# Causal attention: the diagonal mask moved from a product on the scores to a minimum on the probabilities

## The chip, the cores and the metric

The kernel runs on one core of one Trainium2 chip. The metric is the device time of one execution in microseconds (us), the median over the runs. Engines are called by the profile's names: PE is TensorE's matmuls, PEld its weight loads, DVE is VectorE, ACT is ScalarE, POOL is GpSimd, SP issues most DMAs.

## The reference, cut to what matters

One transformer layer on 4096 tokens of 512 features. After a layer norm, one branch is causal attention with 16 heads of 32 features, the other a gated feed-forward net; both are added to the input. What the change touches is this:

```python
scores = jnp.einsum('bhqd,bhkd->bhqk', Q, K) / jnp.sqrt(jnp.asarray(D, Q.dtype))
causal = jnp.tril(jnp.ones((T, T), dtype=bool))
scores = jnp.where(causal, scores, jnp.asarray(-jnp.inf, scores.dtype))
probs = jax.nn.softmax(scores, axis=-1)
return jnp.einsum('bhqk,bhkd->bhqd', probs, V)
```

A key that lies behind the query gets probability zero. Keys and queries are cut into blocks of 128; only blocks on the diagonal hold both kinds.

## The kernel before

The token phase (up to 929 us of the profiled span) makes q, k, v and the feed-forward branch. The attention phase follows. It goes head by head, and a head is a row of 72 **slots**, numbered 0 to 71. Each slot n has one pair of key blocks against a tile of 512 queries (for tile i the pairs of key blocks below it, and then two diagonal pairs). The pairs with a mask, the **diagonal** ones, are slots 0, 1, 4, 5, 10, 11, 18, 19, 28, 29, 40, 41, 54, 55, 70 and 71: always two neighbours, the first 896 columns wide in all, the second 384; every other pair has 1024.

Everything is an order written out by hand, engine by engine, with semaphores between them:

- TensorE in slot n: scores of pair n+1, first key block (`score_step(it, n + 1, 0)`), into one of two PSUM banks; the product of the probabilities of pair n-3 with the values (`product_step`); scores of pair n+1, second key block; then the search batches of this slot (`pe_search`), if it has any.
- ScalarE in slot n: two exponentials (line 1226), one per key block, from the score banks to the f32 buffer `probs`. A score step waits until the exponential two steps back has emptied its bank.
- The product of a pair is done in one of two ways. Where n is a multiple of 3 it is an f32 matmul on `probs` (line 1062, four passes). Elsewhere (`in_halves`) it is three 16-bit passes (line 1074): twice on the upper halves of `probs`, and once on `probs_low`, which GpSimd makes by a subtraction (`low_part`, line 985), for two slots of three.
- The **search** finds, one head ahead, each query's greatest score, which shifts the exponentials. It has 34 **batches** a head, counted here from 0. Most are four matmuls into the four PSUM banks `search` (line 850), and then one `reduce_max` of VectorE over 128x2048 values (line 883). Batches 6 and 29 are two half reductions (line 887), the last four, for diagonal blocks, are one of line 891 and one of line 893. `search` has no second set of banks in the loop: `pe_search` waits for the row maxima of the batch before (`search_used`), and DVE waits for the matmuls (`search_ready`).

Which slot has which batch is decided by `batch_slots`: it gives each slot a length in passes of TensorE (`passes_of`) and spreads the 34 batches evenly over these lengths. The search ahead runs during 15 of the 16 heads; in the last one TensorE and VectorE have the output projection beside the pairs. The first head's own search runs ahead of slot 0. A diagonal pair's mask is two more matmuls of 128 columns behind each of its two score steps (lines 1037 to 1039), which add -1e30 where a key must not be seen; the two go to two halves of the array side by side.

Of the kernel before, what the change touches and what calls it, by code (L numbers as in the profile page):

```python
# [6 lines left out]
F32 = mybir.dt.float32  # L7
# [7 lines left out]
P = 128  # L15
# [14 lines left out]
THRESHOLD = 0.1  # L30
EPS = 1e-5
MASKED = -1e30


LIFT = 18 * math.log(2.0) * math.sqrt(D)
# [14 lines left out]
def token_phase(nc, a, keep, scratch):  # L50
    with ExitStack() as ctx:  # L51
# [135 lines left out]

        @block.gpsimd
        def _(pool):
            for name in ("ident", "ident16", "mask_kq", "mask_qk"):  # L190
                nc.gpsimd.memset(keep[name][:, :], 0.0).then_inc(const_zero, 1)
            pool.wait_ge(const_zero, 4)
            for name in ("ident", "ident16"):
                m = keep[name][:, :]
                nc.gpsimd.affine_select(out=m, in_=m, compare_op=ALU.not_equal, fill=1.0, base=0,
                                        pattern=[[-1, P]], channel_multiplier=1).then_inc(const_done, 1)

            for name, sign in (("mask_kq", 1), ("mask_qk", -1)):
                m = keep[name][:, :]
                nc.gpsimd.affine_select(out=m, in_=m, compare_op=ALU.is_ge, fill=MASKED, base=0,  # L200
                                        pattern=[[sign, P]], channel_multiplier=-sign)\
                    .then_inc(const_done, 1)
            nc.gpsimd.memset(v_rows[:, :, :, 1, :], 1.0).then_inc(const_done, 1)

            pool.wait_ge(peak_ready, 1)
            nc.gpsimd.partition_all_reduce(peak[:, 1, 0:3], peak[:, 0, 0:3], P,
                                           bass.bass_isa.ReduceOp.max).then_inc(peak_all, 1)

            for n in range(1, NPRE, 2):
                pool.wait_ge(slab_cast, n + 1)  # L210
                nc.gpsimd.tensor_copy(slab_target(n), stage8[:, n % 2, :]).then_inc(wide_pool, 1)

                if n == 2 * CC + 1:
                    pool.wait_ge(peak_ready, 2)
                    nc.gpsimd.partition_all_reduce(peak[:, 1, 3:7], peak[:, 0, 3:7], P,
                                                   bass.bass_isa.ReduceOp.max).then_inc(peak_all, 1)
# [425 lines left out]
BATCHES = search_batches()  # L642
NPAIR = len(PAIRS)
NIT = 2 * NPAIR
in_halves = lambda n: n % 3 != 0
splits_before = lambda n: sum(1 for m in range(n) if in_halves(m))
NSPLIT = splits_before(NIT)
# [26 lines left out]
def width_of(n):  # L674
    return sum(st[3] for st in PAIRS[n % NPAIR][1])


def passes_of(n):

    steps = lambda m: PAIRS[m % NPAIR][1]  # L680
    masks = [0.25 for st in steps(n + 1) if st[4]]
    m = (n - PV_LAG) % NIT
    return width_of(n + 1) / QT + sum(masks) + (3 if in_halves(m) else 4) * steps(m)[0][3] / QT


def batch_slots():
# [19 lines left out]
def searched_in(head, slot):  # L706

    return head + (2 if slot >= BEGIN_SLOT else 1)
# [40 lines left out]
def attention_phase(nc, a, keep, scratch, out):  # L749
    with ExitStack() as ctx:  # L750
# [40 lines left out]
        scores_ready = sem("scores_ready")  # L791
        exp_done = sem("exp_done")
        low_done = sem("low_done")
        v_high = sem("v_high")
        v_split = sem("v_split")
        pv_done = sem("pv_done")
# [164 lines left out]
        @block.gpsimd  # L961
        def _(pool):
            for b in (0, 1):
                nc.gpsimd.memset(k_sb[b][ROWS:ROWS + 1, :], 1.0).then_inc(filled, 1)  # L964
                pool.wait_ge(filled, b + 1)
            nc.gpsimd.memset(row_max[:, :, :], MASKED).then_inc(filled, 1)
            nc.gpsimd.memset(zeros[:, :], 0.0).then_inc(filled, 1)
            for b in (0, 1):
                nc.gpsimd.memset(v_parts[b][:, :, D:2 * D], 1.0).then_inc(filled, 1)
                nc.gpsimd.memset(v_parts[b][:, :, 3 * D:4 * D], 0.0).then_inc(filled, 1)  # L970
            pool.wait_ge(peak_ready, 1)
            nc.gpsimd.partition_all_reduce(w_peak[:, 1:2], w_peak[:, 0:1], P,
                                           bass.bass_isa.ReduceOp.max).then_inc(peak_all, 1)

            def split_v(b, count):
                pool.wait_ge(v_high, count)
                nc.gpsimd.tensor_tensor(v_parts[b][:, :, 2 * D:3 * D], v_sb[b][:, :, 0:D],
                                        v_parts[b][:, :, 0:D], ALU.subtract).then_inc(v_split, 1)

            def low_part(it, n):  # L980

                pool.wait_ge(exp_done, it * (2 * NIT) + (2 * n + 2))
                pool.wait_ge(pv_done, it * NIT + (n + 1))
                width, buf = width_of(n), splits_before(n) % NL_BUF
                nc.gpsimd.tensor_tensor(probs_low[:, buf, 0:width], probs[:, n % NP_BUF, 0:width],  # L985
                                        probs_high[:, n % NP_BUF, 0:width, 1], ALU.subtract)\
                    .then_inc(low_done, 1)

            split_v(0, 1)
            with pool.Fori(0, LAST_IT) as it:  # L990
                for n in range(NIT):
                    if in_halves(n):
                        low_part(it, n)
                    if n % NPAIR == CONVERT_SLOT + 2:
                        split_v(1 - n // NPAIR, it * 2 + (n // NPAIR + 2))
            for n in range(NPAIR):
                if in_halves(n):
                    low_part(LAST_IT, n)
                if n == CONVERT_SLOT + 2:
                    split_v(1, LAST_IT * 2 + 2)  # L1000
            for slot in range(TAIL):
                if slot < NPAIR and in_halves(NPAIR + slot):
                    low_part(LAST_IT, NPAIR + slot)
                for u in units_in(slot + 1):
                    pool.wait_ge(parts_in[u % RING], 32 * (u // RING + 1))
                    nc.gpsimd.tensor_tensor(parts[:, u % RING, 0, :], parts[:, u % RING, 0, :],  # L1006
                                            parts[:, u % RING, 1, :], ALU.add).then_inc(parts_added, 1)

        @block.tensor
        def _(pe):  # L1010
# [10 lines left out]
            def score_step(it, n, x):  # L1021

                head, k = divmod(n, NPAIR)
                s, m = head % 2, 2 * n + x
                if k == 0 and x == 0:
                    pe.wait_ge(shift_loaded[s], it * 16 + (head // 2 + 1) * 16)
                if m >= BANKS:
                    pe.wait_ge(exp_done, it * (2 * NIT) + (m + 1 - BANKS))
                i, steps = PAIRS[k]
                j, q0, _, width, diag = steps[x]  # L1030
                bank = scores[m % BANKS]
                for h in HALVES:
                    mm = nc.tensor.matmul(bank[h:h + 2 * D, 0:width],  # L1033
                                          k_sb[s][0:ROWS + 1, j * P + h:j * P + h + 2 * D],
                                          q_sb[s][0:ROWS + 1, i * QT + q0:(i + 1) * QT],
                                          start=True, stop=not diag)
                for h in HALVES if diag else ():
                    mm = nc.tensor.matmul(bank[h:h + 2 * D, 0:P], keep["ident16"][:, h:h + 2 * D],  # L1038
                                          keep["mask_kq"][:, :], start=False, stop=True)
                mm.then_inc(scores_ready, 1)  # L1040

            def product_step(it, n):
# [9 lines left out]
                if first_pair:  # L1052
                    pe.wait_ge(out_copied, it * (2 * NT) + (tile + 1))
                pe.wait_ge(exp_done, it * (2 * NIT) + (2 * n + 2))
                if i == 0 and first_pair:
                    nc.tensor.matmul(bank[2 * D:P, :], zeros[:, :], probs[:, n % NP_BUF, 0:QT],  # L1056
                                     start=True, stop=False)
# [70 lines left out]
        def _(dve):  # L1128
# [21 lines left out]
            for k in range(BEGIN_SLOT, NPAIR):  # L1150
                for c in batches_at(k):
                    dve_search(dve, search_base(0, 1), c)

            def slot(it, n, last=False):
                head, k = divmod(n, NPAIR)
                ahead = searched_in(head, k)
                if k == BEGIN_SLOT and not (last and head == 1):
                    dve_shift(dve, search_base(it, head + 1))
                base = search_base(it, ahead) if not last or ahead == 1 else None
                for c in batches_at(k) if base else ():  # L1160
                    dve_search(dve, base, c)
                if base and k == END_SLOT:
                    dve_max(dve, base)
# [241 lines left out]
def build(nc, a, out):  # L1405
# [10 lines left out]
    with ExitStack() as ctx:  # L1416
# [2 lines left out]
            "x": sb(ctx, "x_sb", [P, NB, C], F32),  # L1419
            "ident": sb(ctx, "ident", [P, P], F32),  # L1420
            "ident16": sb(ctx, "ident16", [P, P], BF16),
            "mask_kq": sb(ctx, "mask_kq", [P, P], BF16),
            "mask_qk": sb(ctx, "mask_qk", [P, P], BF16),
            "v_scale": sb(ctx, "v_scale", [P, 1], F32),
        }
# [41 lines left out]
```

## Time and profile before

| | us |
|---|---|
| median of 3 runs (2914.91 to 2916.21) | 2915.86 |
| the profiled execution | 2921.34 |
| its span in the trace | 2919.5 |
| PE busy | 2577.7 (88%) |
| DVE busy | 1673.2 (57%) |
| ACT busy | 1562.3 (54%) |
| POOL busy | 1393.8 (48%) |

The profiled execution is 5.5 us above the median. Busy shares are averages over phases of different kinds; what a stage waits for is read from its own rows. Shapes are partitions x elements. In a row of a timeline the bracket tells how long the engine had sat idle ahead of it, and what it had waited for.

### The profile page before, as it was taken

Reading aid. Unit: us, or ns where it says so; the run is one execution under the profiler, and the core shown is the slowest. Engines: PE = TensorE matmul, PEld = TensorE weight load, DVE = VectorE, ACT = ScalarE, POOL = GpSimd, SP = SyncE. Lnnn points to the kernel's source line nnn. Section 1 sums busy time; section 2 is a strip of 40 time slices with the busy share of each in tenths; the row PEclk is TensorE's granted clock in tenths of the full one; section 3 lists DMA queues with packets and bytes.
Section 4 is the critical chain, followed back from the end, with each engine's and each line's share of the span. In section 5 each row is a group of like instructions: output and inputs, shape, how many; then the busy total and the mean of one; then the engine's idle time right before and its main releaser. Section 6 shows DMA issues by size and latency. Waiting matters only on the chain.

```text
span 2919.5 us, 56945 instructions
## 1 busy us (share of the span) xinstructions
PE 2577.7 (88%) x19865; PEld 1125.8 (39%) x19888; DVE 1673.2 (57%) x1320; ACT 1562.3 (54%) x2830; POOL 1393.8 (48%) x846
## 2 busy tenths in 40 slices
PE   4899999999945999999999899899899899996685
PEld 1344444444412344344344344344343443442232
DVE  6633333333258766766666667667667567662543
ACT  4422222222201776777777677677677677764332
POOL 1000000000011776777768677678678677775443
PEclk9999999999976999999999999999999999998888
DMA  7211011101132122121221221221211212203433
GB/s 274 76 58 58 13 44 57 57 15 42 58 85 42 47 68 52 42 77 35 59 73 32 63 65 43 63 53 48 67 48 53 69 35 59 63 18 109 145 126 116
DMA packets 167461, 190.33 MB, mean 65 GB/s; under 512 B 94540, under 2 KB 112460, under 8 KB 167196
## 3 DMA queue, kind: packets, MB, share of 16 engines
q1 hardware_dynamic: 162284, 173.97, 19.9%
q10 hardware_dynamic: 4912, 12.87, 1.4%
q8 instruction: 161, 2.64, 0.4%
q14 instruction: 104, 0.85, 0.1%
HBM read 110.91 MB, written 75.76 MB: 64 GB/s over the span
## 4 chain that ended last, share of the span: by engine, by line
PE 44%; DVE 12%; issue 8%; POOL 3%; ACT 3%; DMA 1%; ACTq 0%; SPq 0%; POOLq 0%
PE scores_out L1033 14%; DVE row_max L883 10%; PE scores_out L1074 10%; PE scores_out L1062 9%; PE search L850 5%; ACT probs L1226 3%; POOL probs_low L985 2%; PE search L868 2%; PE search L873 1%; PE search L1121 1%; POOL parts L1006 1%; DVE row_max L887 1%; PE scores_out L1038 1%; DVE row_max L893 1%; PE scores_out L1056 1%
## 5 line engine op out<-in xcount | busy, mean ns | idle before, releaser
L1226 ACT ACTIVATE probs<-scores_out 128x512 f32<-128x512 f32 (+3 forms) x2304 | 1242.1, 561 | 605.7 <-PE scores_out L1033 355.8
L985 POOL TENSOR_TENSOR probs_low<-probs 128x1024 f16<-128x1024 f32 (+2 forms) x768 | 1296.3, 1703 | 544.7 <-ACT probs L1226 521.4
L883 DVE TENSOR_REDUCE row_max<-search 128x4 f32<-128x2048 f32 x434 | 995.2, 2293 | 352.7 <-PE search L850 352.7
L1033 PE MATMUL scores_out<-q_sb,k_sb 97*64 97x512 f16 (+3 forms) x4608 | 849.5, 375 | 92.8 <-ACT probs L1226 64.6
L1033 PEld LDWEIGHTS scores_out<-q_sb,k_sb 97*64 97x64 f16 x4608 | 271.1, 108 | 614.3 <-ACT probs L1226 399.1
L1074 PE MATMUL scores_out<-probs,v_parts 128*64 128x512 bf16 (+3 forms) x3072 | 452.1, 364 | 0.0
L1062 PE MATMUL scores_out<-probs,v_sb 128*64 128x512 f32 (+1 forms) x1536 | 416.7, 596 | 0.0
L964 POOL MEMSET k_sb<- 1x4096 f16 x2 | 7.0, 3506 | 739.4 <-POOLq L51 739.3
L268 PE MATMUL tok_ps<-xt_part,gate_up 128*128 128x512 f16 x1536 | 333.9, 379 | 4.6 <-DVE fuse L505 2.8
L1074 PE MATMUL scores_out<-probs_low,v_parts 128*64 128x512 f16 (+3 forms) x1536 | 302.1, 354 | 0.0
L850 PE MATMUL search<-attn_part,parts 32*128 32x512 f16 x1736 | 175.4, 394 | 88.8 <-DVE row_max L883 63.8
L268 PEld LDWEIGHTS tok_ps<-xt_part,gate_up 128*128 128x128 bf16 x1536 | 149.7, 98 | 187.5 <-DVE fuse L505 5.6
L505 DVE SCALAR_TENSOR_TENSOR fuse<-tok_ps,up_scale,gate 128x512 f32<-128x512 f32 x96 | 72.1, 751 | 253.3 <-PE tok_ps L268 243.5
L1074 PEld LDWEIGHTS scores_out<-probs,v_parts 128*64 128x64 f16 x3072 | 170.9, 111 | 76.3 <-issue 3.2
L291 PE MATMUL tok_ps<-down,fuse_part 128*128 128x512 bf16 x745 | 168.0, 379 | 14.3 <-DVE fuse_part L511 13.5
L249 PE MATMUL tok_ps<-xt_part,w_qk_sb 128*128 128x512 f16 x768 | 169.6, 381 | 8.8 <-DVE qk_part L464 7.3
L362 ACT ACTIVATE gate<-tok_ps,gu_scale_sb 128x512 f32<-128x512 f32 x96 | 65.8, 686 | 186.7 <-PE tok_ps L268 186.7
L1121 PE MATMUL search<-w_proj_sb,attn_part 128*128 128x512 f16 x384 | 102.4, 425 | 53.3 <-DVE attn_part L1177 44.4
L850 PEld LDWEIGHTS search<-attn_part,parts 32*128 32x128 f16 x1736 | 43.9, 91 | 252.7 <-DVE row_max L883 192.3
L346 ACT ACTIVATE qk_part<-tok_ps,feat 128x512 f16<-128x512 f32 x64 | 44.0, 688 | 154.9 <-PE tok_ps L249 146.1
L1074 PEld LDWEIGHTS scores_out<-probs_low,v_parts 128*64 128x64 f16 x1536 | 97.2, 108 | 74.9 <-POOL probs_low L985 7.5
L1038 PE MATMUL scores_out<-mask_kq,ident 128*64 128x128 bf16 x1024 | 123.5, 224 | 0.0
(141 smaller groups left out, 1844.3 us busy)
## 6 DMA issues: line engine op xcount, KB each, us to landing
out_scratch<-out_sb SPq DMA_DIRECT2D x120, 256.0 KB
qk_scratch<-qk_part SPq DMA_DIRECT2D x128, 128.0 KB, 2.0
v_scratch<-v_rows SPq DMA_DIRECT2D x32, 512.0 KB, 2.6
attn_part<-qk_scratch SPq DMA_DIRECT2D x32, 512.0 KB
v_sb<-v_scratch SPq DMA_DIRECT2D x16, 1024.0 KB, 10.7
parts<-out_scratch SPq DMA_DIRECT2D x32, 512.0 KB
k_sb<-qk_scratch SPq DMA_DIRECT2D x96, 128.0 KB, 2.5
q_sb<-qk_scratch SPq DMA_DIRECT2D x48, 224.0 KB, 3.7
```

The costliest lines, as they stand in the source:

```text
L249: mm = nc.tensor.matmul(acc[n % 2][:, :], w_qk[:, n // CC, wp, c, f * P:(f + 1) * P], xt_part[:, xp, c, :], **edge)
L268: mm = nc.tensor.matmul(gu[k][i % 2][:, :], gate_up[:, k, c, i * P:(i + 1) * P], xt_part[:, part, c, :], start=(c == 0 and part == 0), sto ...
L291: mm = nc.tensor.matmul(acc[n % 2][:, :], fuse_part[:, part, i, b * P:(b + 1) * P], down[:, i, :], start=(i == 0 and part == 0), stop=(i = ...
L850: mm = nc.tensor.matmul(banks[:, x, :], q_rep[b][tile, g * P:(g + 1) * P], k_rep[b][tile, j * QT:(j + 1) * QT], start=True, stop=True)
L883: ins = nc.vector.reduce_max(row_max[:, g * TB:(g + 1) * TB, j], banks[:, :, :], AX.X)
L985: nc.gpsimd.tensor_tensor(probs_low[:, buf, 0:width], probs[:, n % NP_BUF, 0:width], probs_high[:, n % NP_BUF, 0:width, 1], ALU.subtract)\
L1033: mm = nc.tensor.matmul(bank[h:h + 2 * D, 0:width], k_sb[s][0:ROWS + 1, j * P + h:j * P + h + 2 * D], q_sb[s][0:ROWS + 1, i * QT + q0:(i + ...
L1038: mm = nc.tensor.matmul(bank[h:h + 2 * D, 0:P], keep["ident16"][:, h:h + 2 * D], keep["mask_kq"][:, :], start=False, stop=True)
L1062: mm = nc.tensor.matmul(bank[HALVES[x]:HALVES[x] + 2 * D, q0:QT], v_sb[s][:, j, :], probs[:, n % NP_BUF, col:col + width], start=first_pai ...
L1074: mm = nc.tensor.matmul(bank[HALVES[x]:HALVES[x] + 2 * D, q0:QT], v_parts[s][:, j, at:at + 2 * D], rhs, start=first_pair and part == 0 and ...
L1121: mm = nc.tensor.matmul(search[m % 2][:, :], attn_part[:, i % 2, ap, c, b * P:(b + 1) * P], w_proj[:, wp, c, :], start=(c == 0 and p == 0) ...
L1226: nc.scalar.activation(probs[:, n % NP_BUF, col:col + width], scores[m % BANKS][:, 0:width], ACT.Exp, scale=EXP_SCALE).then_inc(exp_done, 1)
```

## The change

The mask products of the scores are gone, and with them the constant `mask_kq`. GpSimd makes a constant f32 tile `limit` instead: 3e38 where the key may be seen, and 0 elsewhere. In each diagonal slot VectorE takes, after both exponentials, the minimum of the two 128-column blocks of `probs` and this tile, in place (`clear_masked`: one instruction of 128x2x128 f32, both inputs in SBUF). It stands ahead of that slot's row maxima in VectorE's order. A new semaphore `triangle_done` holds back GpSimd's `low_part` and TensorE's `product_step` of a diagonal pair until its minimum is done. `passes_of` no longer counts the masks, so `batch_slots` gives another table.

```diff
@@ in attention_phase, the planner
 def passes_of(n):
 
     steps = lambda m: PAIRS[m % NPAIR][1]
-    masks = [0.25 for st in steps(n + 1) if st[4]]
     m = (n - PV_LAG) % NIT
-    return width_of(n + 1) / QT + sum(masks) + (3 if in_halves(m) else 4) * steps(m)[0][3] / QT
+    return width_of(n + 1) / QT + (3 if in_halves(m) else 4) * steps(m)[0][3] / QT
@@ GpSimd, low_part
+                if on_diagonal(n):
+                    pool.wait_ge(triangle_done, it * NDIAG + (diagonals_before(n) + 1))
                 pool.wait_ge(exp_done, it * (2 * NIT) + (2 * n + 2))
                 pool.wait_ge(pv_done, it * NIT + (n + 1))
@@ TensorE, score_step
                     mm = nc.tensor.matmul(bank[h:h + 2 * D, 0:width],
                                           k_sb[s][0:ROWS + 1, j * P + h:j * P + h + 2 * D],
                                           q_sb[s][0:ROWS + 1, i * QT + q0:(i + 1) * QT],
-                                          start=True, stop=not diag)
-                for h in HALVES if diag else ():
-                    mm = nc.tensor.matmul(bank[h:h + 2 * D, 0:P], keep["ident16"][:, h:h + 2 * D],
-                                          keep["mask_kq"][:, :], start=False, stop=True)
+                                          start=True, stop=True)
@@ TensorE, product_step
                 pe.wait_ge(exp_done, it * (2 * NIT) + (2 * n + 2))
+                if on_diagonal(n):
+                    pe.wait_ge(triangle_done, it * NDIAG + (diagonals_before(n) + 1))
@@ VectorE
+            def clear_masked(it, n):
+
+                dve.wait_ge(exp_done, it * (2 * NIT) + (2 * n + 2))
+                start = PAIRS[n % NPAIR][1][1][2]
+                blocks = probs[:, n % NP_BUF, 0:2 * start].rearrange("p (x q) -> p x q", x=2)[:, :, 0:P]
+                nc.vector.tensor_tensor(blocks, blocks, keep["limit"][:, :].unsqueeze(1).broadcast_to([P, 2, P]),
+                                        ALU.min).then_inc(triangle_done, 1)
+
             def slot(it, n, last=False):
                 head, k = divmod(n, NPAIR)
                 ahead = searched_in(head, k)
+                if on_diagonal(n):
+                    clear_masked(it, n)
```

In the new table eight batches stand one slot later: batch 4 goes from slot 4 to 5, batch 8 from 12 to 13, 19 from 35 to 36, 22 from 41 to 42, 24 from 45 to 46, 25 from 47 to 48, 26 from 49 to 50, and 29 from 55 to 56. The others stay: batches 2, 3, 5, 6, 7 and 9 at slots 0, 2, 6, 9, 11 and 15, batches 10 to 18 at every second slot from 17 to 33, batches 20, 21, 23, 27 and 28 at 37, 39, 43, 51 and 53, batches 30 to 33 at 57, 60, 62 and 63, and batches 0 and 1 of the head after at slots 68 and 69. Two places show it.

TensorE around slots 35 and 36, before; the names are those of the tiles, `search` rows are a batch, `scores_out<-q_sb,k_sb` rows a score step:

```order
L1033 MATMUL scores_out<-q_sb,k_sb 64x512 x2
L846 REGISTER_ALU
L850 MATMUL search<-attn_part,parts 128x512 x4
L1028 REGISTER_ALU
L1033 MATMUL scores_out<-q_sb,k_sb 64x512 x2
L1062 MATMUL scores_out<-probs,v_sb 64x512 x2
L1028 REGISTER_ALU
L1033 MATMUL scores_out<-q_sb,k_sb 64x512 x2
L1028 REGISTER_ALU
L1033 MATMUL scores_out<-q_sb,k_sb 64x512 x2
L1074 MATMUL scores_out<-probs,v_parts 64x512 x4
L1069 REGISTER_ALU
```

The batch in the third row is batch 19, at the end of slot 35; batch 20 stands 14 rows further on, two slots later. After the change, the same place, from the last score step of slot 36 on:

```order
L1041 MATMUL scores_out<-q_sb,k_sb 64x512 x2
L852 REGISTER_ALU
L856 MATMUL search<-attn_part,parts 128x512 x4
L1036 REGISTER_ALU
L1041 MATMUL scores_out<-q_sb,k_sb 64x512 x2
L1081 MATMUL scores_out<-probs,v_parts 64x512 x4
L1076 REGISTER_ALU
L1081 MATMUL scores_out<-probs_low,v_parts 64x512 x2
L1036 REGISTER_ALU
L1041 MATMUL scores_out<-q_sb,k_sb 64x512 x2
L852 REGISTER_ALU
L856 MATMUL search<-attn_part,parts 128x512 x4
```

Batch 19 now stands at the end of slot 36 (third row), and batch 20, the last row, one slot behind it, with two score steps and one product between them.

VectorE in slots 2 to 6 of the loop, before; the rows are batches 3, 4, 5 and the two halves of batch 6:

```order
L883 TENSOR_REDUCE row_max<-search 128x4
L881 REGISTER_ALU
L883 TENSOR_REDUCE row_max<-search 128x4
L881 REGISTER_ALU
L883 TENSOR_REDUCE row_max<-search 128x4
L881 REGISTER_ALU
L887 TENSOR_REDUCE row_max<-search 128x4 x2
```

And after, from slot 1 on; `probs<-probs,limit` is a minimum:

```order
L1166 TENSOR_TENSOR probs<-probs,limit 128x2x128
L887 REGISTER_ALU
L889 TENSOR_REDUCE row_max<-search 128x4
L1163 REGISTER_ALU
L1166 TENSOR_TENSOR probs<-probs,limit 128x2x128
L1163 REGISTER_ALU
L1166 TENSOR_TENSOR probs<-probs,limit 128x2x128
L887 REGISTER_ALU
L889 TENSOR_REDUCE row_max<-search 128x4
L887 REGISTER_ALU
L889 TENSOR_REDUCE row_max<-search 128x4
```

The minima are those of slots 1, 4 and 5, and the row maxima are batches 3, 4 and 5. The minima of 4 and 5 have no batch between them, and batches 4 and 5 are now neighbours behind both.

## Rows read from the trace of the kernel before

**Rows 1.** The page: busy time per engine, and the chain by line.

```profile
PE 2577.7 (88%) x19865; PEld 1125.8 (39%) x19888; DVE 1673.2 (57%) x1320; ACT 1562.3 (54%) x2830; POOL 1393.8 (48%) x846
...
PE scores_out L1033 14%; DVE row_max L883 10%; PE scores_out L1074 10%; PE scores_out L1062 9%; PE search L850 5%; ACT probs L1226 3%; POOL probs_low L985 2%; PE search L868 2%; PE search L873 1%; PE search L1121 1%; POOL parts L1006 1%; DVE row_max L887 1%; PE scores_out L1038 1%; DVE row_max L893 1%; PE scores_out L1056 1%
```

**Rows 2.** Who waited for whom, whole run: us in total, times, longest.

```profile
DVE row_max L883 <- PE search L850: 352.7, 419, 7.0
```

**Rows 3.** VectorE in order of time, one head: start, us, idle before.

```profile
1728.32 2.29 DVE L883 TENSOR_REDUCE row_max<-search 128x4 f32<-128x2048 f32 x1 [0.50 <-PE search L850]
...
1734.77 2.29 DVE L883 TENSOR_REDUCE row_max<-search 128x4 f32<-128x2048 f32 x1 [0.82 <-PE search L850]
1739.25 2.36 DVE L887 TENSOR_REDUCE row_max<-search 128x4 f32<-128x1024 f32 x2 [2.19 <-PE search L857]
1742.11 2.29 DVE L883 TENSOR_REDUCE row_max<-search 128x4 f32<-128x2048 f32 x1 [0.50 <-PE search L850]
1744.91 2.29 DVE L883 TENSOR_REDUCE row_max<-search 128x4 f32<-128x2048 f32 x1 [0.50 <-PE search L850]
1749.13 2.29 DVE L883 TENSOR_REDUCE row_max<-search 128x4 f32<-128x2048 f32 x1 [1.93 <-PE search L850]
...
1769.68 2.29 DVE L883 TENSOR_REDUCE row_max<-search 128x4 f32<-128x2048 f32 x1 [0.50 <-PE search L850]
1772.52 2.29 DVE L883 TENSOR_REDUCE row_max<-search 128x4 f32<-128x2048 f32 x1 [0.55 <-PE search L850]
1775.45 2.29 DVE L883 TENSOR_REDUCE row_max<-search 128x4 f32<-128x2048 f32 x1 [0.64 <-PE search L850]
...
1784.08 2.29 DVE L883 TENSOR_REDUCE row_max<-search 128x4 f32<-128x2048 f32 x1 [0.69 <-PE search L850]
...
1789.71 2.29 DVE L883 TENSOR_REDUCE row_max<-search 128x4 f32<-128x2048 f32 x1 [0.55 <-PE search L850]
...
1804.00 2.29 DVE L883 TENSOR_REDUCE row_max<-search 128x4 f32<-128x2048 f32 x1 [0.50 <-PE search L850]
1807.00 2.36 DVE L887 TENSOR_REDUCE row_max<-search 128x4 f32<-128x1024 f32 x2 [0.71 <-PE search L857]
```

**Rows 4.** TensorE in order of time, same head, slots 42 to 46.

```profile
1786.75 0.41 PE L1033 MATMUL scores_out<-q_sb,k_sb 97*64 97x512 f16 x2
...
1789.59 0.41 PE L1033 MATMUL scores_out<-q_sb,k_sb 97*64 97x512 f16 x2
...
1790.77 0.41 PE L1033 MATMUL scores_out<-q_sb,k_sb 97*64 97x512 f16 x2 [0.21 <-ACT probs L1226]
...
1792.20 0.39 PE L850 MATMUL search<-attn_part,parts 32*128 32x512 f16 x4
1792.52 0.41 PE L1033 MATMUL scores_out<-q_sb,k_sb 97*64 97x512 f16 x2
```

**Rows 5.** TensorE in order of time, a mask product and what follows it.

```profile
1642.56 0.22 PE L1038 MATMUL scores_out<-mask_kq,ident 128*64 128x128 bf16 x2
...
1642.62 0.38 PE L1033 MATMUL scores_out<-q_sb,k_sb 97*64 97x512 f16 x2
```

**Rows 6.** Groups by line and shape, VectorE and GpSimd: busy us, mean ns.

```profile
L1171 DVE TENSOR_TENSOR v_parts<-parts 128x512 f32<-128x512 f32 x32 | 51.2, 1599 | 84.0 <-POOL parts L1006 84.0
...
L530 DVE TENSOR_TENSOR x_sb<-x_sb,ffn_out 128x512 f32 x24 | 16.6, 692 | 3.5 <-DVE ffn_out L526 0.9
...
L555 DVE TENSOR_TENSOR fuse<-fuse_part,use_ra 128x128 f32<-128x128 f32 x8 | 1.7, 291 | 0.0
...
L985 POOL TENSOR_TENSOR probs_low<-probs 128x896 f16<-128x896 f32 x80 | 135.7, 1696 | 79.0 <-ACT probs L1226 56.9 <-PE scores_out L1074 22.1
```

**Rows 7.** GpSimd and VectorE in order of time, in the last head.

```profile
2680.25 1.89 POOL L985 TENSOR_TENSOR probs_low<-probs 128x1024 f16<-128x1024 f32 x1
...
2680.32 2.36 DVE L1171 TENSOR_TENSOR v_parts<-parts 128x512 f32<-128x512 f32 x1 [4.59 <-POOL parts L1006]
```

**Rows 8.** GpSimd in order of time, low parts of slots 4 and 5.

```profile
1731.07 2.46 POOL L985 TENSOR_TENSOR probs_low<-probs 128x896 f16<-128x896 f32 x2 [1.69 <-ACT probs L1226]
```

More of the change, by code:

```diff
@@ L32 @@
 MASKED = -1e30
+LARGEST = 3e38
 LIFT = 18 * math.log(2.0) * math.sqrt(D)
@@ L189, in _ @@
         def _(pool):
-            for name in ("ident", "ident16", "mask_kq", "mask_qk"):
+            for name in ("ident", "ident16", "mask_qk"):
                 nc.gpsimd.memset(keep[name][:, :], 0.0).then_inc(const_zero, 1)
+            nc.gpsimd.memset(keep["limit"][:, :], LARGEST).then_inc(const_zero, 1)
             pool.wait_ge(const_zero, 4)
@@ L196, in _ @@
                                         pattern=[[-1, P]], channel_multiplier=1).then_inc(const_done, 1)
[L198 to L202, printed above, removed]
+            m = keep["limit"][:, :]
+            nc.gpsimd.affine_select(out=m, in_=m, compare_op=ALU.is_ge, fill=0.0, base=0,
+                                    pattern=[[1, P]], channel_multiplier=-1).then_inc(const_done, 1)
+            m = keep["mask_qk"][:, :]
+            nc.gpsimd.affine_select(out=m, in_=m, compare_op=ALU.is_ge, fill=MASKED, base=0,
+                                    pattern=[[-1, P]], channel_multiplier=1).then_inc(const_done, 1)
             nc.gpsimd.memset(v_rows[:, :, :, 1, :], 1.0).then_inc(const_done, 1)
@@ L644 @@
 NIT = 2 * NPAIR
+on_diagonal = lambda n: PAIRS[n % NPAIR][1][0][4]
+diagonals_before = lambda n: sum(1 for m in range(n) if on_diagonal(m))
+NDIAG = diagonals_before(NIT)
 in_halves = lambda n: n % 3 != 0
@@ L793, in attention_phase @@
         low_done = sem("low_done")
+        triangle_done = sem("triangle_done")
         v_high = sem("v_high")
@@ L1029, in score_step @@
                 i, steps = PAIRS[k]
-                j, q0, _, width, diag = steps[x]
+                j, q0, _, width, _ = steps[x]
                 bank = scores[m % BANKS]
@@ L1421, in build @@
             "ident16": sb(ctx, "ident16", [P, P], BF16),
-            "mask_kq": sb(ctx, "mask_kq", [P, P], BF16),
+            "limit": sb(ctx, "limit", [P, P], F32),
             "mask_qk": sb(ctx, "mask_qk", [P, P], BF16),
```

## The prediction

> **What bounds the kernel now.** The page comes first. PE is busy 88% of the span, no other engine over 57%, and on the chain that ended last PE's lines lead; but one foreign line is second, DVE's row maxima with 10% [rows 1]. So in places it is not PE that sets the pace. The list of waits has the same pair from the other side: DVE waits 352.7 us for search matmuls, 419 times [rows 2]. Two engines that wait for each other by turns are a ping-pong over one set of banks, and the order of time shows where. I read VectorE's row maxima of one head in the loop [rows 3]; batch 6 is the row of two halves at 1739.25, and the others are counted from it. Start to start, two batches are never closer than 2.80 us (1742.11 to 1744.91): 2.29 of reduction, and 0.50 in which PE sees the banks free, fills them, and DVE starts. Where the idle time is 0.50, the row maximum set the pace; where it is more, PE did. From 1769.68 to 1807.00, batches 16 to 29, there are 13 intervals in 37.32 us, 2.87 each, with idle times of 0.50 to 0.71. There DVE's ping-pong and PE's own work for two slots are almost equal, because the batches stand in every second slot. That even spacing is what the present speed rests on.
>
> **PE's own slot length** is in [rows 4]. Slot 44 (1789.59 to 1790.77) has no batch: 1.18. Slot 45, with an f32 product and a batch, is 1.75. Its search matmuls take 0.32 to the next slot's start (1792.20 to 1792.52). So a slot of 16-bit passes with a batch is some 1.5, and an f32 one without 1.33 (slots 42 and 43 together: 2.84). A three-slot interval is in [rows 3] too: batch 8 to 9, slots 13, 14 and 15, is 4.22.
>
> **What is removed.** 1,024 mask matmuls, 512 pairs. Two of a pair run side by side, and the next score step starts 0.06 after the mask [rows 5]. That is 1.9 us a head for 32 pairs, 31 us in all, if each lies on the path. It does so only where PE sets the pace. Six pairs in the interval from batch 1 to 2 (PE slots 70, 71, 0) save 0.33, those of slot 9 save 0.11, those of slot 27 0.11. In slots 10, 17, 18, 28, 53 and 69 PE waits for a row maximum behind them and would only wait longer: nothing. Slots 3, 4, 39, 40 and 54 are in the intervals below.
>
> **What is moved.** Eight batches stand one slot later. Slots already at even spacing become 3+1 instead of 2+2. A spacing of three costs PE's three slots, about 4 us, in which DVE idles; a spacing of one costs 2.80, in which PE idles. Together 6.9 to 7.0 instead of some 5.7. By interval, per head:
>
> - Batches 18 to 21 were 8.63 (1775.45 to 1784.08). Now slots 34, 35 and 36 lie ahead of batch 19, the kinds of the 4.22 row; batch 20 follows at 2.80; 21 comes 0.11 earlier than in its old 2.99. Sum 9.90, so +1.27.
> - Batches 21 to 23 were 5.63 (1784.08 to 1789.71). Now slots 40, 41 and 42: 0.32 to leave the search, slot 40 0.9 (an estimate: 1.18 less the columns that its narrow scores lack), slot 41 1.18, slot 42 up to its search 1.43 (as 1790.77 to 1792.20 in [rows 4]), sum 3.8; then 2.80. So +0.97.
> - Batches 23 to 28 were 14.29 (to 1804.00). Now three slots (0.32 + 1.18 + 1.33 + 1.2 = 4.03), two (0.32 + 1.2 + 1.43 = 2.95), then two, one and two, all held by DVE (2.80 each). Sum 15.38, so +1.09.
> - Batches 28 to 29 were 3.00. Now slots 54, 55 and 56: 0.32 + 1.06 (1.33 less narrow scores, an estimate) + 1.18 + 1.2 = 3.8. So +0.8. What follows 29 is as before.
> - Batches 6 to 9 were 9.88 (1739.25 to 1749.13), with one slot and then three between 7, 8 and 9. Now they are even: 2.86, then PE's 2.85, then 2.9. Alone that would be -1.3. The minima below take some back.
> - Batches 3 to 5 were 6.45 (1728.32 to 1734.77). Now batch 4 comes after slots 3, 4 and 5: 6.45 less slot 6, an f32 one with a batch (1.75), and less four masks, 4.46. Batch 5 follows at 2.80: 7.26, so +0.8 before the minima.
>
> **What is added.** 256 minima on DVE. No row has this form. Two inputs from SBUF take 0.69 at 512 columns and 0.29 at 128 [rows 6], so 256 columns are 0.42. That is the low end. The high end is in the same group: L1171, the same form at 512 columns, has a mean of 1.60. One such [rows 7]: it starts 0.07 behind a GpSimd subtraction and ends 0.51 after that one's end, 2.36 instead of 0.69. It waited for the GpSimd instruction and then ran its 0.5. So a minimum that finds GpSimd in a low part lasts until that part's end and some 0.28 more, up to 2.1 us. The Trainium skill, SBUF — State Buffer, section Who interferes with whom, says so as a rule: a VectorE instruction with two inputs in SBUF contends with a GpSimd one that reads SBUF, the first to issue holds the port for its whole length, and the loser fully blocks. The trace agrees (2.36 against 0.69); without that rule slot 5 below would cost 0.65 less a head, 10 us in all.
>
> Which minima meet a low part? GpSimd's low part of a diagonal pair now waits for its own minimum, so a first minimum usually finds GpSimd idle. In slots 10/11, 18/19, 28/29, 40/41 and 54/55 VectorE is still in the row maximum before when both pairs' exponentials are done. Both minima then follow each other, and I take it that the second starts before the first's low part does: 0.42 + 0.42 + 0.1 = 0.95. The 0.50 gap of the ping-pong hides as much, 0.45 is late. Behind 11 this delays batch 7, and 8 after it (+0.4, so batches 6 to 9 are -0.9). Behind 29 it delays batch 16, and the next idle time is 0.55, only 0.05 of slack: +0.4. Behind 19, 41 and 55 the next batch has room. In slots 4/5 DVE is free. The first minimum runs at once, the low part of 896 columns starts (1.70 [rows 6]), and slot 5's exponentials are done before its end, since both low parts run without a gap (2.46 [rows 8]). So the second minimum waits for it. In the head of the rows the low part would run from 1731.4 (0.42 behind its 1731.07, the mask's 0.1 taken off) to 1733.1, the minimum to 1733.4, and batch 4 start at 1733.45 instead of 1732.8 (1728.32 + 4.46): 0.65 late, and with it batch 5 and PE. Behind single minima (slots 1, 70, 71, 0) the gap or free time hides it. Queued behind a minimum are also the low part and the product three slots later; a low part late by up to 2.3 us has that much room or meets a PE that stalls for a row maximum anyway.
>
> **Sum a head:** -0.33 -0.11 -0.11 +1.45 (batches 3 to 5 with the wait) -0.9 +0.4 +1.27 +0.97 +1.09 +0.8 = +4.5 us. Times the 15 heads with a search ahead, 68 us. In the last head no batch is moved: up to 2 us of masks saved, and sixteen minima that may each be blocked beside the projection; I take +3. Together +71: 2921.3 for the profiled execution becomes 2992. It stands 5.5 above the median of the runs, so 2987 for that.
>
> **The rivals.**
>
> A, GpSimd gets in between. If the low part starts ahead of the second minimum in 10/11 and 28/29, batches 7 and 16 are late by 2 us more. Batch 7 and 16 together: +4 a head, 60 us, 3047. For it: L1171 starts 0.07 after a subtraction that the same event could have preceded [rows 7]. Against: the low part must first hear of the minimum's end, and VectorE's next instruction needs no such news.
>
> B, the other side: faster. The masks' 31 us come off, because PE at 88% is the bound everywhere and the moved batches cost nothing. 2885. It holds if the stall of a spacing of one is won back by shorter slots behind it. Against it: batch 8 to 9 is 4.22 right after a stall [rows 3], nothing won back. It decides where a 3+1 pair costs under 0.4 us more than 2+2.
>
> C, no change: the stalls are half as large, and minima hide wholly, so that gains and losses meet: 2916.
>
> D, only the moves count, minima are 0.42 everywhere and hidden: 4.5 less 0.4, 0.4 and 0.65 gives 3.05 a head, 46 us, 2962.
>
> **Chances.** My forecast with the half-sized doubts around it (2960 to 3015): 0.58. A 0.14, D or something a little below 0.15, C 0.05, B 0.08. The range 2940 to 3035 leaves out B, C and most of A. What a measurement of this kernel can tell from no change is some 0.2%, 6 us. Faster by more: 0.08; within: 0.04; slower: 0.88.
>
> **What would show it.** The mask line is gone. VectorE in order of time: intervals near 4.2 then 2.8 at batches 18 to 20, 3.8 to 4 then 2.8 at 21 to 23, and an even 2.9 at 7 to 9. Batch 4 starts right behind a minimum of over 1.5 us; the other minima last 0.42 in most slots, with a mean of 0.5 to 0.7. PE's wait for row maxima grows by 3 to 5 us a head. If the 3+1 intervals sum to under 6.2, the moves are mis-sized and the forecast is too high; if batches 7 and 16 start 2.5 us or more after the one before has ended, A holds.

## The result and the profile after

The changed kernel takes 2977.48 us (median; 2976.15 to 2978.29), the one before 2916.03 on the same chip. The ratio is 1.0207, 95% interval 1.0189 to 1.0225: 2.1% slower, 61.5 us. The profiled execution's span is 2975.3 us. The page of the changed kernel, busy times and the chain by line, and from its list of waits who waited for whom (us, times, longest):

```profile
PE 2570.9 (86%) x18864; PEld 1089.3 (37%) x18864; DVE 1765.1 (59%) x1576; ACT 1559.5 (52%) x2830; POOL 1394.5 (47%) x846
...
PE scores_out L1041 13%; DVE row_max L889 12%; PE scores_out L1081 8%; PE scores_out L1069 8%; PE search L856 5%; ACT probs L1243 3%; POOL probs_low L993 2%; PE search L874 2%; DVE row_max L893 1%; PE search L1128 1%; PE search L879 1%; POOL parts L1014 1%; DVE row_max L899 1%; PE scores_out L1063 1%; DMA late_sums<-out_scratch 1%
```

```profile
DVE row_max L889 <- PE search L856: 284.1, 370, 3.3
```

TensorE has 1,001 recorded matmuls less (the 1,024 masks, against some records missing before) and is busy 7 us less, in a span that is 56 us longer. VectorE is busy 92 us more. Its row maxima have 12% of the chain instead of 10% [rows 1]. The wait for search matmuls has shrunk from 352.7 to 284.1 us [rows 2]: some of what was idle is now filled with minima. None of this tells a cause. The order of time does. VectorE of the changed kernel, the same head as in [rows 3]; start, us, and idle time before:

```profile
1750.22 2.29 DVE L889 TENSOR_REDUCE row_max<-search 128x4 f32<-128x2048 f32 x1 [0.21 <-PE search L856]
...
1753.71 2.29 DVE L889 TENSOR_REDUCE row_max<-search 128x4 f32<-128x2048 f32 x1 [0.86 <-PE search L856]
1756.24 0.42 DVE L1166 TENSOR_TENSOR probs<-probs,limit 128x256 f32<-128x256 f32 x1 [0.24 <-ACT probs L1243]
1756.86 0.42 DVE L1166 TENSOR_TENSOR probs<-probs,limit 128x256 f32<-128x256 f32 x1 [0.19 <-ACT probs L1243]
1758.21 2.29 DVE L889 TENSOR_REDUCE row_max<-search 128x4 f32<-128x2048 f32 x1 [0.93 <-PE search L856]
1761.00 2.29 DVE L889 TENSOR_REDUCE row_max<-search 128x4 f32<-128x2048 f32 x1 [0.50 <-PE search L856]
1765.38 2.36 DVE L893 TENSOR_REDUCE row_max<-search 128x4 f32<-128x1024 f32 x2 [2.09 <-PE search L863]
1767.66 0.75 DVE L1166 TENSOR_TENSOR probs<-probs,limit 128x256 f32<-128x256 f32 x2
1768.32 2.29 DVE L889 TENSOR_REDUCE row_max<-search 128x4 f32<-128x2048 f32 x1
1771.12 2.29 DVE L889 TENSOR_REDUCE row_max<-search 128x4 f32<-128x2048 f32 x1 [0.50 <-PE search L856]
1774.04 2.29 DVE L889 TENSOR_REDUCE row_max<-search 128x4 f32<-128x2048 f32 x1 [0.63 <-PE search L856]
...
1791.56 2.29 DVE L889 TENSOR_REDUCE row_max<-search 128x4 f32<-128x2048 f32 x1 [0.61 <-PE search L856]
1793.77 0.75 DVE L1166 TENSOR_TENSOR probs<-probs,limit 128x256 f32<-128x256 f32 x2
1794.43 2.29 DVE L889 TENSOR_REDUCE row_max<-search 128x4 f32<-128x2048 f32 x1
1797.23 2.29 DVE L889 TENSOR_REDUCE row_max<-search 128x4 f32<-128x2048 f32 x1 [0.50 <-PE search L856]
1800.15 2.29 DVE L889 TENSOR_REDUCE row_max<-search 128x4 f32<-128x2048 f32 x1 [0.63 <-PE search L856]
1804.37 2.29 DVE L889 TENSOR_REDUCE row_max<-search 128x4 f32<-128x2048 f32 x1 [1.92 <-PE search L856]
1807.17 2.29 DVE L889 TENSOR_REDUCE row_max<-search 128x4 f32<-128x2048 f32 x1 [0.50 <-PE search L856]
1810.03 2.29 DVE L889 TENSOR_REDUCE row_max<-search 128x4 f32<-128x2048 f32 x1 [0.57 <-PE search L856]
...
1813.80 2.29 DVE L889 TENSOR_REDUCE row_max<-search 128x4 f32<-128x2048 f32 x1 [0.81 <-PE search L856]
1816.60 2.29 DVE L889 TENSOR_REDUCE row_max<-search 128x4 f32<-128x2048 f32 x1 [0.50 <-PE search L856]
1820.80 2.29 DVE L889 TENSOR_REDUCE row_max<-search 128x4 f32<-128x2048 f32 x1 [1.90 <-PE search L856]
...
1832.11 2.29 DVE L889 TENSOR_REDUCE row_max<-search 128x4 f32<-128x2048 f32 x1 [0.50 <-PE search L856]
...
1836.06 1.23 DVE L893 TENSOR_REDUCE row_max<-search 128x4 f32<-128x1024 f32 x1 [1.00 <-PE search L863]
```

The first two rows are batches 2 and 3, then come the minima of slots 4 and 5, and batches 4, 5 and 6 (1758.21, 1761.00, 1765.38). L1166 rows are minima. Start to start, batches 18 to 21 (1800.15, 1804.37, 1807.17, 1810.03) read 4.22, 2.80, 2.86. Before they were 2.80, 2.84 and 2.99. The idle time of 1.92 ahead of batch 19 is TensorE's three slots; at the next one, 0.50, VectorE is the one waited for. All intervals of this head, in us:

| batches | before | after | difference | predicted |
|---|---|---|---|---|
| 1 to 2 | 3.78 | 3.51 | -0.27 | -0.33 |
| 2 to 3 | 2.80 | 3.49 | +0.69 | 0 |
| 3 to 5 | 6.45 | 7.29 | +0.84 | +1.45 |
| 5 to 6 | 4.48 | 4.38 | -0.10 | -0.11 |
| 6 to 9 | 9.88 | 8.66 | -1.22 | -0.9 |
| 9 to 14 | 14.75 | 14.62 | -0.13 | 0 |
| 14 to 15 | 3.00 | 2.90 | -0.10 | -0.11 |
| 15 to 17 | 5.64 | 5.67 | +0.03 | +0.4 |
| 18 to 21 | 8.63 | 9.88 | +1.25 | +1.27 |
| 21 to 23 | 5.63 | 6.57 | +0.94 | +0.97 |
| 23 to 28 | 14.29 | 15.51 | +1.22 | +1.09 |
| 28 to 29 | 3.00 | 3.95 | +0.95 | +0.8 |
| whole head (batch 0 to the next head's batch 0) | 110.35 | 114.43 | +4.08 | +4.5 |

The intervals left out differ by 0.01 at most.

The fifteen heads with a search are not all like this one. Seven are: each of them is 4.05 to 4.09 longer. In six others TensorE stands still once, for 3.1 to 3.9 us in both kernels, ahead of the score step of slot 3. That is the place where its loop over two heads starts the next round. The first batch behind the stop, before and after, and a stretch of the kernel before (from and to, length, busy time of PE, PEld, DVE, ACT and POOL, granted clock, DMA share, GB/s):

```profile
1842.54 0.64 PE L1033 MATMUL scores_out<-q_sb,k_sb 97*64 97x512 f16 x2 [3.92 <-issue]
1847.96 2.29 DVE L883 TENSOR_REDUCE row_max<-search 128x4 f32<-128x2048 f32 x1 [7.00 <-PE search L850]
```

```profile
1871.67 0.64 PE L1041 MATMUL scores_out<-q_sb,k_sb 97*64 97x512 f16 x2 [3.59 <-issue]
1877.91 2.29 DVE L889 TENSOR_REDUCE row_max<-search 128x4 f32<-128x2048 f32 x1 [0.92 <-PE search L856]
```

```profile
1842.53:1847.20 4.67, 4.67 (x24) 2.26 (x24) 0.00 (x0) 1.07 (x3) 0.00 (x0) 0.51 0.87 208
```

Behind the stop of 3.92 us the granted clock is 0.51 for 4.67 us, near the lower of its two levels (1.2 and 2.4 GHz), and two matmuls of a score step take 0.64 instead of 0.41. These six heads go from 116.60 to 120.16 us on average, +3.56: batches 3 to 5 grow by 0.37 there (12.66 to 13.03) instead of 0.84. Why less is not shown. The first head is 2.91 longer, and the last one with a search 2.96. From the first batch to the last that adds up to 55.7 us, which is the difference of the two profiled spans (55.8). The medians are 61.5 apart mainly because the profiled execution before was over 5 us above its median. So fifteen times 4.08, which would be 61, is not where the 61.5 come from.

### The profile page after: what moved, and what is told of

Same layout as the page of the kernel before. It is cut to its first block, busy times and chain, and to the rows that moved or that the text cites. A ratio compares the mean times of both kernels' runs of the same rounds, so it can differ in the third digit from the quotient of the medians.

```text
span 2975.3 us, 55836 instructions
## 1 busy us (share of the span) xinstructions
PE 2570.9 (86%) x18864; PEld 1089.3 (37%) x18864; DVE 1765.1 (59%) x1576; ACT 1559.5 (52%) x2830; POOL 1394.5 (47%) x846
## 4 chain that ended last, share of the span: by engine, by line
PE 39%; DVE 15%; issue 9%; ACT 4%; POOL 4%; DMA 1%; ACTq 0%; SPq 0%; POOLq 0%; DVEq 0%
PE scores_out L1041 13%; DVE row_max L889 12%; PE scores_out L1081 8%; PE scores_out L1069 8%; PE search L856 5%; ACT probs L1243 3%; POOL probs_low L993 2%; PE search L874 2%; DVE row_max L893 1%; PE search L1128 1%; PE search L879 1%; POOL parts L1014 1%; DVE row_max L899 1%; PE scores_out L1063 1%; DMA late_sums<-out_scratch 1%
## 5 line engine op out<-in xcount | busy, mean ns | idle before, releaser
L889 DVE TENSOR_REDUCE row_max<-search 128x4 f32<-128x2048 f32 x434 | 994.7, 2292 | 284.1 <-PE search L856 284.1
L1081 PE MATMUL scores_out<-probs,v_parts 128*64 128x512 bf16 (+3 forms) x3072 | 461.5, 367 | 0.0
L1081 PEld LDWEIGHTS scores_out<-probs,v_parts 128*64 128x64 f16 x3072 | 180.6, 111 | 75.2 <-issue 4.1
L1166 DVE TENSOR_TENSOR probs<-probs,limit 128x256 f32<-128x256 f32 x256 | 106.3, 450 | 48.2 <-ACT probs L1243 48.2
```

The lines of the kernel that those rows point to most:

```text
L889: ins = nc.vector.reduce_max(row_max[:, g * TB:(g + 1) * TB, j], banks[:, :, :], AX.X)
L1081: mm = nc.tensor.matmul(bank[HALVES[x]:HALVES[x] + 2 * D, q0:QT], v_parts[s][:, j, at:at + 2 * D], rhs, start=first_pair and part == 0 and ...
L1166: nc.vector.tensor_tensor(blocks, blocks, keep["limit"][:, :].unsqueeze(1).broadcast_to([P, 2, P]), ALU.min).then_inc(triangle_done, 1)
```

## The experiments

All were timed in several rounds beside the kernel before. Head times are from batch 0 to the next head's batch 0, in a head without the stop, in the profiled execution, in us.

| kernel | median us | before, beside it | ratio, 95% interval | head |
|---|---|---|---|---|
| old table, minima | 2915.69 | 2915.49 | 1.0001 (0.9992 to 1.0010) | 110.28 |
| new table, masks | 2979.63 | 2915.49 | 1.0220 (1.0206 to 1.0234) | 114.75 |
| old table, neither | 2904.45 | 2915.49 | 0.9963 (0.9949 to 0.9976) | 109.47 |
| even table, minima | 2875.79 | 2915.49 | 0.9863 (0.9848 to 0.9878) | 107.65 |
| old table, VectorE's added time doubled | 2973.99 | 2917.55 | 1.0189 (1.0168 to 1.0210) | 115.66 |
| even table, masks | 2885.44 | 2917.55 | 0.9891 (0.9875 to 0.9908) | 108.17 |
| even table and batch 33 moved, minima | 2862.56 | 2917.55 | 0.9810 (0.9794 to 0.9827) | 106.71 |

**The changed kernel with the old table.**

```diff
+    masks = [0.25 for st in steps(n + 1) if st[4]]
     m = (n - PV_LAG) % NIT
-    return width_of(n + 1) / QT + (3 if in_halves(m) else 4) * steps(m)[0][3] / QT
+    return width_of(n + 1) / QT + sum(masks) + (3 if in_halves(m) else 4) * steps(m)[0][3] / QT
```

> The changed kernel, with the masks counted again in passes_of, so that the search batches stand in the slots of before; the minima, their waits and the missing mask products stay. Theory: the loss is that of the moved batches. By the intervals of the changed kernel that have nothing to do with them, a head then stands to before as -0.3 (batch 1 to 2), +0.7 (2 to 3, where the product of pair 70 waits for a late low part), -0.2, -0.1, -0.1, -0.1 in the rest: about 0, so 2913 us, between 2905 and 2925. Rival, the minima and their waits are the loss and the table is harmless: 2960 or more.

Measured: 2915.69 us, no difference from before within 0.1%. The minima, the new semaphore and the missing mask products together are worth nothing, and the whole loss goes with one line of the planner. VectorE in this kernel, batches 15, 16 and 17 with the two minima of slots 28 and 29 between the first two:

```profile
1763.25 2.29 DVE L890 TENSOR_REDUCE row_max<-search 128x4 f32<-128x2048 f32 x1 [0.61 <-PE search L857]
1765.45 0.75 DVE L1167 TENSOR_TENSOR probs<-probs,limit 128x256 f32<-128x256 f32 x2
1766.12 2.28 DVE L890 TENSOR_REDUCE row_max<-search 128x4 f32<-128x2048 f32 x1
1768.91 2.29 DVE L890 TENSOR_REDUCE row_max<-search 128x4 f32<-128x2048 f32 x1 [0.51 <-PE search L857]
```

Batch 15 ends at 1765.54, batch 16 starts at 1766.12: 0.58 for both minima, where 0.50 was idle before.

**The kernel before with the new table.** The same line the other way round, in the kernel before.

> The kernel before with its mask products and without minima; only passes_of no longer counts the masks, so that eight batches stand one slot later. Theory: +4.6 us a head in 15 heads, as in the intervals of the changed kernel plus 0.1 for each diagonal slot in them that keeps its masks: 2985 us, between 2965 and 2995, which is as slow as the changed kernel or slower. Rival, the minima are the loss: 2916.

Measured: 2979.63 us, as slow as the changed kernel, without a minimum in it. The rival, that the minima are the loss, falls by both runs. VectorE, batches 18 to 21:

```profile
1801.06 2.29 DVE L882 TENSOR_REDUCE row_max<-search 128x4 f32<-128x2048 f32 x1 [0.64 <-PE search L849]
1805.27 2.29 DVE L882 TENSOR_REDUCE row_max<-search 128x4 f32<-128x2048 f32 x1 [1.92 <-PE search L849]
1808.07 2.29 DVE L882 TENSOR_REDUCE row_max<-search 128x4 f32<-128x2048 f32 x1 [0.50 <-PE search L849]
1811.05 2.29 DVE L882 TENSOR_REDUCE row_max<-search 128x4 f32<-128x2048 f32 x1 [0.69 <-PE search L849]
```

4.21, 2.80 and 2.98: the same 3+1 spacing and the same two idle times, 1.92 and 0.50, as in the changed kernel. A head costs +4.40, and one with the stop +3.74 (116.60 to 120.34).

**Neither masks nor minima, old table.**

```diff
-                if on_diagonal(n):
-                    clear_masked(it, n)
...
-                if on_diagonal(n):
-                    pe.wait_ge(triangle_done, it * NDIAG + (diagonals_before(n) + 1))
...
-LIFT = 18 * math.log(2.0) * math.sqrt(D)
+LIFT = -60 * math.log(2.0) * math.sqrt(D)
```

> The old table, and neither mask products nor minima nor their waits: queries see all keys of a diagonal block, and the shift of the exponentials is lowered so that nothing overflows. This shows what the mask products cost. Theory: they are worth something only where TensorE sets the pace, some 0.9 us a head and up to 2 in the last: 2900 us. Rival, each pair of them is worth its 0.06 us everywhere: 2885.

Measured: 2904.45 us, 11 us under before. That is all that leaving out the mask products brings with this table, of the 31 that 512 pairs of 0.06 would be. (In this kernel every query sees all keys of its diagonal block.) A head gives 0.88. The interval 2 to 3 is 2.80 again here, against 3.48 in the run with the old table and minima, so its 0.69 comes from the minima or their waits. Against this kernel the minima with their waits cost 11 us too (2915.69 to 2904.45; 0.81 a head, 110.28 to 109.47): masks and minima are worth the same with the old table, and neither is free.

**An even table with minima.** Batch 8 to slot 13 (which the new table does too), batch 1 to slot 70.

```diff
 BATCH_SLOT = batch_slots()
+BATCH_SLOT[8] = 13
+BATCH_SLOT[1] = NPAIR - 2
```

> As e1_old_table, but batch 8 in slot 13 instead of 12, which the new table does too, and batch 1 in slot 70 instead of 69, so that neither follows its neighbour after one slot and the minimum of pair 70 no longer stands behind a row maximum. Theory: -1.2 us a head at batches 6 to 9, -0.9 at 0 to 2, and the 0.7 of the late low part goes: about 2.8 a head below e1, 2872 us, between 2865 and 2885. Rival, spacing does not matter: as e1.

Measured: 2875.79 us, 1.4% faster than before. A head is 2.63 shorter than with the old table: 1.30 at batches 8 to 9, 0.63 at 1 to 2, 0.69 at 2 to 3. (With the stop it is 2.41 shorter.) Batches 1, 2 and 3 of this kernel and the minima of slots 71 and 0 between the first two:

```profile
1703.87 2.29 DVE L892 TENSOR_REDUCE row_max<-search 128x4 f32<-128x2048 f32 x1 [0.17 <-PE search L859]
1706.08 0.75 DVE L1169 TENSOR_TENSOR probs<-probs,limit 128x256 f32<-128x256 f32 x2
1706.75 2.28 DVE L892 TENSOR_REDUCE row_max<-search 128x4 f32<-128x2048 f32 x1
...
1709.54 2.29 DVE L892 TENSOR_REDUCE row_max<-search 128x4 f32<-128x2048 f32 x1 [0.17 <-PE search L859]
```

**VectorE's added time doubled, old table.**

```diff
+                nc.vector.reduce_max(keep["spare"][:, n % 16, :], keep["limit"][:, :].unsqueeze(1).broadcast_to([P, 2, P]),
+                                     AX.X)
                 nc.vector.tensor_tensor(blocks, blocks, keep["limit"][:, :].unsqueeze(1).broadcast_to([P, 2, P]),
```

> As e1_old_table, and ahead of each minimum one more VectorE instruction of about the same length (a reduction over the constant tile into a spare one, with one input, which nobody waits for). It asks how much of the minima's VectorE time is covered. Theory: the two minima of a pair of slots fit into the 0.50 us between two row maxima but for 0.08, so the cover is used up, and two more instructions of 0.34 to 0.4 come on top: +0.7 to 0.8 us in the intervals 6 to 7, 15 to 16 and 21 to 22, less at 10 to 11, some more where low parts come late: 2 to 3 us a head, 2945 to 2960 us. Rival, VectorE's time is free because TensorE is the bound: 2916.

Measured: 2973.99 us, 58 more than with the old table (timed apart) and 14 above the end of what I expected. The direct part came as expected: intervals 6 to 7, 10 to 11, 15 to 16 and 21 to 22 are each 0.65 to 0.66 longer (11 to 12 gives 0.52 back), 28 to 29 is 0.53. What I had missed is at the head's start: 1 to 2 is 1.84 longer (2 to 3 gives 0.62 back) and 3 to 4 is 1.62 longer. These are intervals of the head at 1743.67. The first, in slots 71 and 0, on VectorE and GpSimd:

```profile
1749.67 0.41 DVE L1169 TENSOR_TENSOR probs<-probs,limit 128x256 f32<-128x256 f32 x1
...
1750.33 1.57 DVE L1169 TENSOR_TENSOR probs<-probs,limit 128x256 f32<-128x256 f32 x1
1751.82 2.28 DVE L890 TENSOR_REDUCE row_max<-search 128x4 f32<-128x2048 f32 x1
```

```profile
1749.65 2.93 POOL L994 TENSOR_TENSOR probs_low<-probs 128x896 f16<-128x896 f32 x2 [4.15 <-PE scores_out L1070]
```

The minimum at 1750.33 begins while GpSimd is in the low part that it began at 1749.65, and takes 1.57 instead of 0.41; the row maximum behind it waits. The second, 3 to 4, is TensorE's clock. TensorE behind batch 3 and two stretches of the same kernel, columns as above:

```profile
1754.48 0.64 PE L1042 MATMUL scores_out<-q_sb,k_sb 97*64 97x512 f16 x2
```

```profile
1750.00:1754.40 4.40, 2.63 (x24) 1.08 (x20) 4.40 (x6) 2.64 (x5) 2.58 (x2) 1.00 0.33 97
1754.48:1757.90 3.42, 3.42 (x16) 1.26 (x13) 2.48 (x2) 0.64 (x2) 2.68 (x2) 0.51 0.34 56
```

TensorE had worked 2.63 of 4.40 us, held up by the late low part and the late row maximum. Then its granted clock was 0.51 for 3.4 us, and batch 4 came late. In the head at 1038.84 TensorE has the same 2.63 of 4.40, the clock stays at 1.00, 3 to 4 is 3.19 as with the old table (3.18), and the head is 114.00. So VectorE's cover is nearly used up: another 0.33 us in each of the 16 diagonal slots, 5.3 us a head, costs 3.7 in that head (110.28 to 114.00). It costs 5.4 in six heads where the clock falls as well, and 3.1 in the six with the stop, where the clock is low at this place in any case. The first head gives 3.6. The last one with a search is 9.4 longer up to batch 33, which is not taken apart.

**The even table with masks instead of minima.** The same two lines as above, in the kernel before.

> The kernel before, with its mask products and without minima; only batch 8 goes to slot 13 and batch 1 to slot 70. Against e4_hand_table it shows what the minima are worth once the spacing is even. Theory: the spacing is nearly all of it, -1.2 us a head at batches 6 to 9 and -0.9 at 0 to 2: 2884 us, between 2878 and 2892, so the minima are worth some 8 us of the 40 of e4. Rival, the gain of e4 needs the minima: 2905 or more.

Measured: 2885.44 us. The even table with minima was timed apart from it, so the ratios to before are compared, 0.9891 and 0.9863. Minima in the place of masks are worth 0.3% once the spacing is right (0.1 to 0.5% by the two intervals), the spacing 1.1%.

**One more batch moved.** `BATCH_SLOT[33] = 64` besides.

> As e4_hand_table, and batch 33 in slot 64 instead of 63, one slot behind batch 32 before. Theory: the last stall of a spacing of one in the loop goes, 0.8 us a head: 2864 us, between 2858 and 2872. Rival, in these slots the long searches of diagonal blocks bind TensorE and the wait is only moved: 2876.

Measured: 2862.56 us, 1.9% faster than before and 3.9% below the changed kernel (2862.56 to 2977.48, timed apart). A head is 0.94 shorter. This is the version that beats both.

## Why the prediction was right, and where its steps were not

It said 2987 us, in a range of 2940 to 3035, and 2977.5 was measured. The main step holds: the loss is that of the moved batches. The four rows of the late part of the head, batches 18 to 29, were forecast at +4.13 and measured +4.36, and the two kernels that exchange the table, and nothing else, move by 62 and 64 us. The slot lengths read from the kernel before were enough for that: 4.22 for three slots was exact. TensorE's saving is real where it sets the pace (-0.27, -0.10, -0.10, and -0.13 at batches 9 to 14, which I had put at nothing), and with the old table the run without any mask puts it at 11 us.

Four smaller steps failed. Their errors partly cancel, so +4.5 against +4.08 a head is closer than the steps deserve.

The step "0.45 is late", for two minima behind a row maximum, was mis-sized: 0.08. I had added their durations and a gap. By the profile each instruction starts 0.08 before the one ahead of it ends, as at 1767.66, so two take 0.75 together and no gap stands before or after. That makes the term at batches 15 to 17 +0.03 instead of +0.4, and the one at 6 to 9 -1.22 instead of -0.9. That the second minimum gets in ahead of the first's low part held, so rival A did not come about.

The step on slots 4 and 5 was too certain. In 11 of the 15 heads with a search the second minimum started 0.04 to 0.05 ahead of GpSimd's low part and took 0.42; in 4 (three of them with the stop) it started 0.03 to 0.11 behind, and took 1.85 to 1.93. One of the latter, VectorE and GpSimd of the changed kernel:

```profile
1406.41 0.42 DVE L1166 TENSOR_TENSOR probs<-probs,limit 128x256 f32<-128x256 f32 x1 [5.75 <-ACT probs L1243]
1407.10 1.93 DVE L1166 TENSOR_TENSOR probs<-probs,limit 128x256 f32<-128x256 f32 x1 [0.26 <-ACT probs L1243]
1408.95 2.28 DVE L889 TENSOR_REDUCE row_max<-search 128x4 f32<-128x2048 f32 x1
```

```profile
1407.07 1.68 POOL L993 TENSOR_TENSOR probs_low<-probs 128x896 f16<-128x896 f32 x1 [6.11 <-ACT probs L1243]
```

The wait for GpSimd is there at the price forecast (end of the low part at 1408.75, end of the minimum at 1409.03, 0.28 later), though the row that the price came from ends 0.54 behind its GpSimd instruction [rows 7], and not 0.51. The Trainium skill, SBUF — State Buffer, section Who interferes with whom, says that the order of issue decides who is blocked. The trace agrees: the minimum of slot 5 takes 0.42 when it starts 0.04 ahead of the low part (1756.86 and 1756.90), and 1.93 when it starts 0.03 behind (1407.10 and 1407.07). But at this place it costs some 0.5 in 4 heads, 2 us, and not 10, and the mean of all minima is 0.45, below the 0.5 to 0.7 that I had named. So batches 3 to 5 are +0.84, the table's part alone.

The step "a low part late by up to 2.3 us has that much room" failed for pair 70. Its minimum stands behind the row maximum of batch 1 and starts 3.2 us after the exponentials. The low part starts at 1749.57 instead of 0.2 after them, and TensorE stops in slot 1 for it. TensorE and GpSimd of the changed kernel:

```profile
1750.34 0.62 PE L1081 MATMUL scores_out<-probs,v_parts 128*64 128x512 bf16 x4
1751.60 0.41 PE L1081 MATMUL scores_out<-probs_low,v_parts 128*64 128x384 f16 x2 [0.65 <-POOL probs_low L993]
```

```profile
1749.57 2.76 POOL L993 TENSOR_TENSOR probs_low<-probs 128x896 f16<-128x896 f32 x2 [3.82 <-ACT probs L1243]
...
1756.90 2.71 POOL L993 TENSOR_TENSOR probs_low<-probs 128x896 f16<-128x896 f32 x2 [1.14 <-ACT probs L1243]
```

That is 0.65 idle, the whole +0.69 of batches 2 to 3, about 10 us in the run. It is gone where there is no minimum, and where batch 1 stands behind that of pair 70. So of the 4.08 a head, 3.4 are the table's and the masks', 0.7 the new wait's. The parts measured apart, in heads without the stop, add up nearly: 4.40 for the table, less 0.88 for the masks, and 0.69, give 4.21.

The step "times the 15 heads" took one head for all. Seven are like it; the six with TensorE's stop are 3.56 longer, the first and the last 2.9 and 3.0. So the searches cost 55.7 us in the profiled executions. The sum had 68, and fifteen heads of +4.08 would be 61.

The last head was priced at +3. It went from 238.5 to 240.4 us, last exponential to last exponential, but the two runs with the old table, with minima and with neither, have 233.7 and 236.8, so nothing can be said of it.

## What to carry to other kernels

Where two engines take turns over one set of buffers and each needs about as long as the other, spacing can be worth more than work: here one slot of displacement turns 2+2 into 3+1 and costs 0.9 to 1.3 us each time, as much as 15 to 20 of the mask pairs at 0.06. A planner that spreads by a count of one engine's passes does not see the other engine's minimum distance, 2.80 us here, and a correct update of its costs can make its table worse; print the table before and after such an edit, and time the edit and the table apart. An instruction put ahead of a long one on a busy engine was nearly free where it fitted the idle gap (0.08 us for two minima); ask of its consumers too whether it comes too late. And read more than one head: a loop's edge, or a fall of the clock, can make every second one different, and a product of one head and a count can agree with the total by luck.

## What the runs showed of the hardware

Back-to-back VectorE instructions overlap in the records by 0.08 us: a 128x256 f32 minimum with two inputs in SBUF takes 0.42 alone and 0.33 in a row. With GpSimd ahead of it in a subtraction that reads SBUF, it took 1.57 to 1.93. The other way round the GpSimd instruction is the longer one: the low parts of slots 4 and 5 took 2.71 together behind a minimum (the row at 1756.90) and 2.46 in the kernel before [rows 8].

Where TensorE's loop starts its next round, it stood still for 3.92 us (before) and 3.59 us (after). Its granted clock was 0.51 for the 4.67 us behind that in the kernel before. In the run with VectorE's added time doubled, the clock fell to 0.51 for 3.4 us behind a stretch in which TensorE was busy 2.63 of 4.40 us. In another head of that run it stayed at 1.00 behind the same stretch. That fall cost 1.6 us a head.
